# Another order of the strands' steps on every engine, in the last two layers of a four-layer network

### What is the reference?

```python
t = t + attn(_ln_t(t))          # layer norm, then mixing by a Fourier transform
t = t + ffn(_ln_t(t))           # layer norm, then a quantized feed-forward
# attn:
h = relu(bn(einsum('bnc,hc->bnh', x, w1)))               # 96 -> 192
X = fft(h, axis=1, norm='ortho')
xr = relu(X.real * rd - X.imag * idg + rb)
xi = relu(X.imag * rd + X.real * idg + ib)
y = ifft(xr + 1j * xi, axis=1, norm='ortho').real
return bn2(einsum('bnh,ch->bnc', y, w2))                 # 192 -> 96
# ffn: qlinear rounds its operands to an 8-bit float and its result to a 16-bit one
return qlinear(relu(qlinear(x, W1, b1)), W2, b2)         # 96 -> 384 -> 96
```

### Which lines change?

The five strings of `turns` are replaced by others of the same length, with the same number of each letter. The functions of the strands, their waits, the four rounds to a fence and everything else stay.

```diff
-        turns = dict(dve="iiiiimiiiiidfddddmdfdddmdfddddfddddddmfdfdddifmddfddiidfidfiddfimfmmfifffffmmfmf",
-                     act="iimmfmffddfmffddmmfmdmdiffmddmfififmfmf",
-                     pool="iiddddddddfddddiddddmm",
-                     pe="imiimfdfmfdfmdffdmfmfififmfmf",
-                     sp="ifigiff")
+        turns = dict(dve="dmiiiiddddfmdmddffimmddddidifddifdfddififddiffiiimfimffdfdmmffddddidddmddffdimff",
+                     act="immifdmmfdfmmfmmffmfdidmffmffdmfdidfdfi",
+                     pool="idddddddfdiddimddddddm",
+                     pe="midimfmfimfdfmdfmffmfdfmfifif",
+                     sp="ifgfiif")
```

### What did one profiled run look like?

The page is one execution under the profiler, slowest core; times in us unless marked ns, Lnnn a source line. Parts: engine busy times, 40 slices in busy tenths (PEclk is TensorE's granted clock), DMA queues, the critical chain, the costliest instruction groups (busy, mean ns, idle before and its releaser), DMA issues. The chain is left out here.

```text
span 29759.9 us, 240158 instructions
## 1 busy us (share of the span) xinstructions
PE 23542.8 (79%) x76374; PEld 11596.1 (39%) x76374; DVE 24631.7 (83%) x22640; ACT 14233.1 (48%) x18039; POOL 19992.7 (67%) x11077
## 2 busy tenths in 40 slices
PE   7888886877887788877887878788878767777777
PEld 3444443333333333333333333333333334444443
DVE  7888886989999899989998999899989956656665
ACT  5666664444444444444444444444444423333333
POOL 5667775777777777777777777777777733333332
PEclk9999998999999999999999999999999977777777
DMA  1000002555555555555555555555555521111111
GB/s 38 14 12 13 12 12 74 155 158 161 154 155 158 161 153 155 159 160 153 155 160 158 154 155 161 158 154 154 161 158 154 156 61 35 36 37 35 35 37 34
DMA packets 1138698, 3274.92 MB, mean 110 GB/s; under 512 B 165446, under 2 KB 179623, under 8 KB 1100580
## 3 DMA queue, kind: packets, MB, share of 16 engines
q1 hardware_dynamic: 1137444, 3259.83, 36.3%
HBM read 2918.80 MB, written 321.13 MB: 109 GB/s over the span
## 5 line engine op out<-in xcount | busy, mean ns | idle before, releaser
L54 POOL TENSOR_TENSOR b_hC<-b_hh,b_Cb 128x784 f32<-128x784 f32 x6144 | 11783.7, 1926 | 4150.5 <-DVE b_hh L1178 3567.2
L1178 DVE TENSOR_TENSOR_SCAN b_hh<-b_dA,PS 128x784 f32<-128x784 f32 x6144 | 10978.7, 1787 | 880.5 <-ACT b_dA L1154 56.9
L50 PE MATMUL PS<-b_hC,ident 128*128 128x512 f32 (+1 forms) x24576 | 9481.0, 508 | 818.0 <-POOL b_hC L54 809.1
L1154 ACT ACTIVATE b_dA<-b_dt,b_Ab 128x784 f32<-128x784 f32 x6144 | 5763.9, 945 | 6303.3 <-DVE b_hh L1178 6105.0
L54 DVE TENSOR_TENSOR PS<-b_dtx,PS 128x784 f32<-128x784 f32 x6144 | 5894.6, 959 | 591.2 <-PE PS L50 586.6
L50 PEld LDWEIGHTS PS<-b_hC,ident 128*128 128x128 f32 x24576 | 4306.9, 194 | 4947.7 <-issue 3128.4
L54 POOL TENSOR_TENSOR a_side_acc<-a_side_acc,a_side_tmp 128x784 f32<-128x784 f32 x1728 | 3231.9, 1875 | 1371.6 <-ACT a_side_tmp L466 1165.1
L50 PE MATMUL PS<-b_stk,b_one 96*128 96x512 bf16 (+1 forms) x8192 | 2161.8, 348 | 2219.7 <-DVE b_hh L1178 1948.2
L64 DVE SCALAR_TENSOR_TENSOR PS<-a_pad,a_ker,PS 128x784 f32<-128x784 f32 x3328 | 3459.6, 1040 | 159.6 <-PE PS L50 39.4
L50 PE MATMUL PS<-a_pad,a_dg 128*128 128x392 f32 x7424 | 2644.1, 513 | 245.5 <-ACT a_o L474 104.3
L50 PEld LDWEIGHTS PS<-b_stk,b_one 96*128 96x128 bf16 x8192 | 584.2, 100 | 4040.6 <-DVE b_hh L1178 3133.6
(11 more groups left out here) (231 smaller groups left out, 28748.6 us busy)
## 6 DMA issues: line engine op xcount, KB each, us to landing
b_Cb<-c_scratch SPq DMA_DIRECT2D x4096, 392.0 KB, 3.5
b_Cb<-c_scratch SPq DMA_DIRECT2D x4096, 196.0 KB, 3.5
x<-out SPq DMA_DIRECT2D x128, 588.0 KB, 5.3
xs_scratch<-b_tA SPq DMA_DIRECT2D x64, 1176.0 KB, 6.0
b_xv<-xs_scratch SPq DMA_DIRECT2D x64, 1176.0 KB, 9.6
y_scratch<-b_yb SPq DMA_DIRECT2D x192, 392.0 KB, 4.2
b_tA<-y_scratch SPq DMA_DIRECT2D x64, 1176.0 KB, 16.0
sz_scratch<-b_tC SPq DMA_DIRECT2D x32, 1176.0 KB, 8.1
```

The costliest lines, as they stand in the source:

```text
L50: return e.matmul(out, lhsT, rhs, start=start, stop=stop, skip_group_check=True)
L54: return e.tensor_tensor(out=out, in0=a, in1=b, op=op)
L1154: e.activation(dA[g % 3][:, :], dtb[g // 16 % 2][:, :], ACT.Exp, scale=Ab[:, o, c_:c_ + 1]).then_inc(S["s_dA"], 1)
L1178: e.tensor_tensor_scan(out=h, data0=a, data1=x, initial=0.0, op0=ALU.mult, op1=ALU.add).then_inc(S["s_scan"], 1)
```

### How fast was the old version?

| what | value |
|---|---|
| median of three executions | 29732.7 us (29729.23 to 29768.58) |
| profiled execution | 29761.77 us, span 29759.9 us |
| TensorE (PE) busy over the span | 23542.8 us (79%) |
| VectorE (DVE) busy | 24631.7 us (83%) |
| ScalarE (ACT) busy | 14233.1 us (48%) |
| GpSimd (POOL) busy | 19992.7 us (67%) |
| granted TensorE clock in the last slices of the span | 0.7 |

### Did it help?

Run time went down by 3.0%.

The kernel after takes 28846.28 us (28846.23 to 28861.45) against 29732.7 us: 886 us less, a ratio of 0.9698 with a 95% interval of 0.9685 to 0.9711. The number of instructions is the same, 240158.

A forecast was written before the change was run, and what follows sets the result against it. The prediction took TensorE as the busiest engine, busy 1512.84 of 2000 us yet idle 24%. Closing 11.7 us of waits over about 64 rounds, other terms cancelling, gave 29,733 - 750 = 28,980 us, between 28,620 and 29,480.

The forecast's parts named there:

- The waits that were to go: TensorE in the last two layers: waits for ScalarE's feed-forward norm squares and the c_xw copy, 11.7 us a round, vanish.
- What was to come back: Round's start, where TensorE's i1 needs VectorE's last d step: new waits, with the join some 3 us a round.
- The join: After every fourth round: with new waits at the round's start it takes some 3 us a round back.
- the strongest rival: Fence experiment: gain lies in overlapping successive rounds; fenced new order about 30,300 to 30,500 us; no chance given.
- The path to a slower kernel: VectorE's string start: d waits for TensorE's i1 and d1, delaying m1 and the rest; 29,930 us; slower 0.09.
- The clock: TensorE in the last two layers: denser work may lift the granted clock of 0.74; gain not sized, let cancel.
- The sum: Last two layers: 11.7 us a round over about 64 full rounds gives 750 us less.
- The terms that were let cancel: TensorE's rounds: c_hs waits (101.0 us in all) and clock gains against some 3 us a round of new waits and join.

The follow-up runs named there:

- the one gap closed alone: Kernel before with one letter of VectorE's string moved, the copy into c_xw (m5) four steps earlier: 29578.61 us, 161 us less (0.9947).

### Why was the prediction right, and which of its terms were not?

**The main cause.** The new strings close waits of TensorE inside each round, by putting a ready step of another strand ahead of the step whose operand is not there yet, and by placing earlier in VectorE's string the steps that TensorE waits for. Three such local moves in the old strings (VectorE's copy into c_xw and one of its norm subtractions four steps earlier, a transform step and an inverse-transform step of TensorE exchanged), with everything else as before, took 626 of the 886 us (29117.82 us), and brought TensorE's idle time in a round from 20.9 to 12.4 us, where the new order has 12.2. The other way round, moving one letter of TensorE's new string, so that the first projection comes ahead of two steps that had filled the time until its operand is ready, cost 577 us (29422.94 us). The remaining 260 us of the gain were not traced to single moves.

**The waits that were to go: right.** The prediction counted 11.7 us a round, two waits of TensorE for the square of the feed-forward norm and one for the copy into c_xw, and held that they would go. They were 11.9 us a round from 25000 to 27000 us; in the trace after they and the mixing norm's squares together cost 0.8.

**What was to come back: wrong in place.** It said that TensorE would find a ready step nearly always and wait chiefly at the start of a round, where the inverse transform needs VectorE's last step of the transform strand. That wait is 9.2 us in 28 rounds, 0.3 us each. TensorE is still idle for 17% of the time. It now waits for GpSimd's 8-bit cast of the normed rows ahead of the first feed-forward product (2.3 us a round, from none), for VectorE's casts ahead of the second (2.4, from 0.9) and for the load that follows the previous pair's store (1.4, from 0.6): 4.6 us a round more than before.

**The join: wrong as a loss.** The prediction let the join after every fourth round take some of the gain back. With a join after every round, one cost 6.9 us in the old order and 6.4 in the new (30089.99 and 29171.33 us), and TensorE's waits at the joins that both kernels have are 3.0 us a round in each, so the change loses nothing there. The same two runs answer the strongest rival: with no round running into the next, the new order was 919 us ahead, so its gain does not come from the seam between rounds.

**The path to a slower kernel: not taken.** VectorE's new string begins with a step of the transform strand, which waits for TensorE, and the prediction gave a chance to the case that this holds up all steps behind it. VectorE does wait there, but its waits for TensorE's transform fell from 9.8 us a round (228.1 us in 69 waits) to 6.1 (172.4 in 29).

**The clock: mis-sized.** The prediction let a higher clock cancel against some 3 us a round of new waits. TensorE's busy time in a round fell from 64.9 to 58.4 us, by 6.5, while the mean granted clock went from 0.74 to 0.80. This is an account, not a separate cause shown: matmuls of constants put into the old order's largest gap raised the clock to 0.77 and saved 47 us (29692.52 us). The kernel with three local moves has the idle time of the new order, a clock of 0.76 and 272 us more than it; the new order with one letter moved has 19.0 us of idle time a round and still a clock of 0.79. So the mean clock does not follow the idle time alone, and what sets it is open.

**The sum.** 750 us were predicted, 11.7 us for each of 64 rounds. Measured were 8.7 us of idle and 6.5 of busy time, 15.2 a round. Of the 68 rounds 60 are full, since the first and last four lack strands: 60 x 15.2 = 912 us, near the 886 measured, and 60 x 11.7 would have been 702. The terms that were let cancel did not: the waits of TensorE for the first projection's results c_hs (1.8) and the shorter busy time (6.5) gave 8.3 us a round, and 4.6 came back. That the predicted 28,980 us is only 134 us above the measured time is in part luck, as counting four full rounds too many (47 us) made up for a part of what the clock gave beyond the new waits.

### What carries over to other kernels?

Where every engine works through a fixed string of steps, read which operand the busiest engine waits for, and then look in the string of the engine that makes it: the copy that cost 5.6 us a round stood ready for 6 us behind steps that TensorE was not waiting for. Moving a few steps by a few places can be worth most of a new schedule: three such moves gave 626 of the 886 us here, and single moves changed the time by 161 and by 577 us. When such gaps close, look at the busy time as well as at the idle time: of 15.2 us a round 6.5 were shorter busy time at a higher clock, though the one gap closed alone (161 us) left the clock at 0.74.

### What did the runs show of the hardware that was not expected?

**The clock can stay down long after a gap.** Stretches of the kernel before, with the granted clock ahead of the last two columns:

```profile
25692.00:25702.00 10.00, 3.96 (x18) 3.25 (x18) 8.94 (x16) 2.85 (x5) 5.05 (x5) 0.60 0.01 2
25702.00:25712.00 10.00, 9.92 (x27) 5.11 (x28) 3.34 (x6) 2.40 (x5) 1.52 (x1) 0.50 0.00 1
25712.00:25722.00 10.00, 9.59 (x23) 4.06 (x23) 6.03 (x9) 3.42 (x4) 2.91 (x1) 0.50 0.31 90
25722.00:25732.00 10.00, 5.46 (x35) 4.31 (x33) 6.85 (x9) 3.26 (x4) 2.75 (x1) 0.84 0.20 60
...
26133.40:26143.00 9.60, 7.80 (x37) 6.91 (x38) 7.59 (x16) 3.00 (x5) 4.79 (x4) 0.50 0.01 2
26143.00:26153.00 10.00, 9.26 (x34) 3.57 (x33) 5.33 (x8) 4.20 (x6) 1.68 (x1) 0.93 0.30 88
```

After the gap of 5.63 us ahead of the first projection the clock is at its lower level, 0.50 or 1.2 GHz, for 20 us in which TensorE is busy for 98%; only then does it rise to 2.4 GHz. It is not always so long: after the same gap in a later round the clock was 0.50 from 26133.40 to 26143 us and 0.93 in the ten behind it. A gap thus costs more than its own length: 16 matmuls of the projection take 3.30 us in this state and 1.71 out of it. The Trainium skill, page "TensorE: Matmul & The Clock Gate", section "What's actually happening", has it that the throttled state is the default and that activity releases it. That the clock is at its lower level after the gap and at its upper one later agrees with it; how late it rose differed between rounds with the same gap, and why is open.

**VectorE and GpSimd hold each other up, and the order decides who pays.** Two steps of VectorE beside the same GpSimd step; first in the kernel before (timeline):

```profile
26070.57 2.78 POOL L54 TENSOR_TENSOR c_sd<-c_ab 99x768 f32<-99x768 f32 x1 [9.99 <-DVE c_ab L54]
...
26071.61 2.57 DVE L54 TENSOR_TENSOR c_x<-c_x,c_o 96x784 f32<-96x784 f32 x1
```

and in the kernel after:

```profile
26259.76 2.12 POOL L54 TENSOR_TENSOR c_sd<-c_ab 99x768 f32<-99x768 f32 x1
26260.13 1.96 DVE L59 TENSOR_SCALAR c_o<-c_o,c_fb2q 96x784 f16<-96x784 f16 x1
```

The addition takes 0.97 us in the median and 2.57 here, the step on c_o 0.42 us in the median of the kernel before and 1.96 here; both end after GpSimd's step has ended, by 0.83 and 0.21 us. GpSimd's step took 1.81 us where it began while VectorE stood idle (26244.23 us, kernel after) and 2.78 and 2.12 here. The new order moves the delay from one VectorE step to another, and the sum stays: 52.5 us of VectorE a round in both kernels. The Trainium skill, page "SBUF — State Buffer", section "SBUF: two separate sides", describes the two engines' shared port pair as an exclusive lock: of a GpSimd instruction and a VectorE instruction that needs the pair (one in a two-port mode, or one with two inputs in SBUF), the one that starts first holds it for its whole duration. The ends of these steps agree with that.
